# A language-model tower on one core: gate products, residual rows and weight halves, first slots and the last output reordered

### Which function is being tuned?

```python
h = concat(row_emb[rows], col_emb[cols])                    # (4, 512, 192)
x = layernorm(h)
zxbcdt = rmsnorm(x) @ in_proj_W                             # z 384, xs 384, B 128, C 128, dt 1
xBC = silu(causal_dwconv(xBC, conv_w, 4 taps) + conv_b)
dt = softplus(dt + dt_bias);  A = -exp(A_log)
state_t = state * exp(dt * A) + dt * xs (x) B               # scan over the 512 steps
y = state_t . C + xs * D
res = x + rmsnorm(y * silu(z), ssm_norm_w) @ out_proj_W
h = h + gelu(rmsnorm(res, norm2_w) @ mlp_W1) @ mlp_W2
v = layernorm(h)
top = argmax(v @ Wg + bg)                                   # one of 4 experts
out = h + (gelu(v @ W1[top] + b1[top]) @ W2[top] + b2[top])
```

### What was edited?

Four things, all of them in the order of calls or in where a result is put, none in what is computed:

- Gate products: all six parts (and the centring of the gate weight) are issued on GpSimd ahead of the second half's chunk ends; GpSimd then waits until VectorE's masks are made before it scales B and C for the second half.
- Convolution and scan: ScalarE's order in three of the convolution steps is new; the high halves of the MLP weight come earlier on ScalarE; on VectorE the residual rows 1,1 come ahead of the mask, and the low halves come ahead of step 11; on TensorE the turn of the residual rows, the turns of gated tiles and the first MLP products are interleaved otherwise.
- First slots: the first lower parts, the turn of hidden rows, the last ranks and the reading of them are in another order; the last ranks use bank 0.
- Last output: the last slot's down product goes to bank 0 and no longer waits for the sum of the slot before it.

```diff
@@ -304,7 +304,11 @@
 
-            return 1 if q < TB - 1 else 7
+            return 1 if q < TB - 1 else 0
+
+        def down_bank(last_slot):
+
+            return 0 if last_slot else 7
 
@@ -698,15 +702,16 @@
 
+            centre_gate()
             dt_in(0)
...
             link(g.tensor_tensor(scal[:, 3:4], euler[:, 0:1], scal[:, 1:2], ALU.pow))
+            gate_dots(0)
             dt_out(0)
...
             segments(1)
-            centre_gate()
-            gate_dots(0)
+            gate_dots(1)
             for b in range(PAIR):
@@ -717,26 +722,26 @@
             last.then_inc(s["folded_out"], 1)
+            gate_dots(2)
             dt_in(1)
             scale_b(0, 1)
-            gate_dots(1)
+            gate_dots(3)
             dt_out(1)
...
             scale_b(0, 2)
-            gate_dots(2)
+            gate_dots(4)
             segments(3)
             pow_gate(0)
-            gate_dots(3)
+            gate_dots(5)
             for b in range(PAIR, NB):
                 chunk_ends(b)
+            pool.wait_ge(s["lm_ready"], NB)
+            scale_b(1, 0)
             for b in range(PAIR, NB):
                 scale_c(b)
-            scale_b(1, 0)
-            gate_dots(4)
             pow_gate(1)
             scale_b(1, 1)
-            gate_dots(5)
             pow_res(0)
@@ -917,14 +922,18 @@
             for n in range(NB * NCT):
+                if n in (10, 11):
+                    tap(n + 2)
                 if n == 10:
-                    tap(n + 2)
                     decays(1)
+                    xtok(XTOK_STEPS[n])
+                if n == 8:
+                    z_silu(Z_STEPS[n - 1])
                 if n:
...
                     z_silu(0)
-                if n - 1 in Z_STEPS:
+                if n != 8 and n - 1 in Z_STEPS:
                     z_silu(Z_STEPS[n - 1])
@@ -933,9 +942,7 @@
                     square(k - 1)
-                if n == 11:
-                    tap(n + 2)
-                if n in XTOK_STEPS:
+                if n in XTOK_STEPS and n != 10:
                     xtok(XTOK_STEPS[n])
@@ -956,6 +963,7 @@
             keep_turned(5)
+            m1_hi(0)
             xtok(13)
@@ -965,6 +973,7 @@
             keep_turned(7)
+            m1_hi(1)
             xtok(15)
@@ -1008,12 +1017,10 @@
             square(9)
-            m1_hi(0)
             keep_turned(8)
             square(10)
-            m1_hi(1)
+            keep_turned(9)
             square_res(1, 0)
-            keep_turned(9)
             square_res(1, 1)
@@ -1022,19 +1029,19 @@
             keep_turned(11)
+            keep_turned(12)
             gelu_up(0)
...
             square(13)
-            keep_turned(12)
-            gelu_up(2)
-            gelu_up(3)
             square(14)
             keep_turned(13)
-            gelu_up(4)
-            gelu_up(5)
+            gelu_up(2)
             square(15)
             keep_turned(14)
+            gelu_up(3)
+            gelu_up(4)
             keep_turned(15)
+            gelu_up(5)
             first_norm_again(2)
@@ -1461,23 +1468,23 @@
             gate_factors(1)
+            sum_dots()
             gate_and_state(10)
...
             res_stats(0)
+            m1_lo()
             gate_and_state(11)
             residual(1, 0)
-            m1_lo()
+            residual(1, 1)
             gate_and_state(12)
...
             res_scaled(0)
-            residual(1, 1)
             residual(1, 2)
             residual(1, 3)
-            sum_dots()
             gate_and_state(13)
+            gate_factors(2)
+            res_stats(1)
             r_lo(0)
-            res_stats(1)
-            gate_factors(2)
             gate_and_state(14)
@@ -1493,9 +1500,9 @@
                 if q:
-                    second_norm(q - 1)
                     if q == TB - 1:
                         slot_table(0)
+                    second_norm(q - 1)
                     if q == 2:
@@ -1543,7 +1550,7 @@
 
-            def add_h1(j, h, par, first=False):
+            def add_h1(j, h, par, first=False, last_slot=False):
 
@@ -1551,24 +1558,23 @@
                 dve.wait_ge(s["y2_psum"], j + 1)
-                V.tensor_tensor(yo[:, par, :], ps[:, 7, D:2 * D], slot_h[:, par, 0:D], ALU.add
+                V.tensor_tensor(yo[:, par, :], ps[:, down_bank(last_slot), D:2 * D], slot_h[:, par, 0:D], ALU.add
                                 ).then_inc(s["y_part"], 1)
                 dve.wait_ge(s["y_part"], j + 1)
-                V.tensor_tensor(yo[:, par, :], ps[:, 7, 0:D], yo[:, par, :], ALU.add).then_inc(s["yo_ready"], 1)
-
+                V.tensor_tensor(yo[:, par, :], ps[:, down_bank(last_slot), 0:D], yo[:, par, :], ALU.add).then_inc(s["yo_ready"], 1)
+
+            lo_rows(2, 0)
             second_norm(TB - 1)
-            lo_rows(2, 0)
+            hidden_lo(0, 0)
             choose(TB - 1)
             slot_limits(1)
-            hidden_lo(0, 0)
             for j in range(PEELED):
                 lo_rows(j + 3, (j + 1) % 2)
+                hidden_lo(j + 1, (j + 1) % 2)
+                add_h1(j, j // 2, j % 2, j < 2)
                 if j == 0:
...
                     first_slots()
-                hidden_lo(j + 1, (j + 1) % 2)
-                add_h1(j, j // 2, j % 2, j < 2)
-                if j == 0:
                     slot_table(1)
@@ -1587,7 +1593,7 @@
                     hidden_lo(j + 1, (j + 1) % 2)
-                add_h1(j, j // 2, j % 2)
+                add_h1(j, j // 2, j % 2, last_slot=j == SLOTS - 1)
 
@@ -1894,26 +1900,26 @@
             out_proj(1, 1)
+            turn_gated(9)
             scan(12)
-            turn_gated(9)
             out_proj(1, 2)
...
             out_proj(1, 3)
+            scan(13)
             turn_res(0)
-            scan(13)
             turn_gated(11)
+            scan(14)
+            turn_gated(12)
             mlp_up(0)
             mlp_up(1)
-            scan(14)
-            turn_gated(12)
-            mlp_up(2)
-            mlp_up(3)
             scan(15)
             turn_gated(13)
+            mlp_up(2)
+            turn_gated(14)
+            mlp_up(3)
             mlp_up(4)
+            turn_gated(15)
             mlp_up(5)
-            turn_gated(NT - 2)
-            turn_gated(NT - 1)
             pe.wait_ge(s["ld_mlp"], 16)
@@ -1953,18 +1959,19 @@
 
-            def down(j, par, e, first=False):
+            def down(j, par, e, first=False, last_slot=False):
 
                 pe.wait_ge(s["hidT_split"], j + 1)
-                if first:
-                    pe.wait_ge(s["ranks_read"], TB)
-                else:
+                if last_slot:
+                    pe.wait_ge(s["xT_split"], SLOTS)
+                elif not first:
                     pe.wait_ge(s["yo_ready"], j)
+                bank = down_bank(last_slot)
                 for c in range(HT):
                     w = slice(c * P, (c + 1) * P)
-                    mm(ps[:, 7, 0:2 * D], hidT[:, par, 0, w], e2[:, bass.ds(e * E2W + c * 2 * D, 2 * D)],
+                    mm(ps[:, bank, 0:2 * D], hidT[:, par, 0, w], e2[:, bass.ds(e * E2W + c * 2 * D, 2 * D)],
                        start=(c == 0), stop=False)
-                    last = mm(ps[:, 7, 0:D], hidT[:, par, 1, w], e2[:, bass.ds(e * E2W + c * 2 * D, D)],
+                    last = mm(ps[:, bank, 0:D], hidT[:, par, 1, w], e2[:, bass.ds(e * E2W + c * 2 * D, D)],
                               start=False, stop=(c == HT - 1))
@@ -1976,19 +1983,22 @@
             pe.wait_ge(s["hid_ready"], 1)
+            turn_hidden(0, 0, True)
             up(2, 0, expert(2))
-            turn_hidden(0, 0, True)
             for j in range(PEELED):
...
                     up(j + 2, par, expert(j + 2))
+                if j == 1:
+                    pe.wait_ge(s["ranks_read"], TB)
                 turn((j + 3) // 2, 1 - par)
-                if j == 0:
-                    ranks(TB - 1)
                 turn_hidden(j + 1, 1 - par)
                 down(j, par, expert(j), j == 0)
+                if j == 0:
+                    pe.wait_ge(s["xT_split"], AHEAD + 1)
+                    ranks(TB - 1)
             pe.wait_ge(s["table_ready"], 3)
@@ -2003,7 +2013,7 @@
             down(j + 1, 1, expert(j + 1))
-            down(j + 2, 0, expert(j + 2))
+            down(j + 2, 0, expert(j + 2), last_slot=True)
 
...
```

### What did one profiled run look like?

How to read it: one execution, slowest core, us unless ns; L and a number is a source line. 1 busy time by engine, 2 the same in 40 slices (tenths; PEclk the granted TensorE clock), 3 DMA queues, 4 the chain that set the end, 5 groups by cost and what they waited for, 6 DMA issues and landing times.

```text
span 323.4 us, 5852 instructions
## 1 busy us (share of the span) xinstructions
PE 279.9 (87%) x1630; PEld 239.4 (74%) x1631; DVE 218.7 (68%) x604; ACT 171.3 (53%) x352; POOL 161.7 (50%) x203
## 2 busy tenths in 40 slices
PE   0699999869989499579799999998879999999981
PEld 0487877758656377457699898978778899999971
DVE  8786999855996945651157689984788844455540
ACT  1464779987869217455851676341243444445520
POOL 8339956896986808007645106060625533333342
PEclk9999999989999879979899999999999999999997
DMA  4390000000000000300233424022213633222110
GB/s 113 52 280 35 2 1 1 2 0 0 0 2 1 0 2 1 89 10 14 86 97 106 142 65 154 29 99 66 98 49 109 189 88 73 63 74 68 44 49 0
DMA packets 18299, 19.02 MB, mean 59 GB/s; under 512 B 5658, under 2 KB 15383, under 8 KB 18210
## 3 DMA queue, kind: packets, MB, share of 16 engines
q1 hardware_dynamic: 16338, 13.96, 16.4%
q0 software_dynamic: 1936, 4.76, 3.9%
HBM read 13.75 MB, written 6.04 MB: 61 GB/s over the span
## 4 chain that ended last, share of the span: by engine, by line
PE 31%; issue 15%; DVE 8%; POOL 5%; ACT 2%; DMA 2%; SPq 2%; DVEq 0%; POOLq 0%; ACTq 0%
PE ps L1597 26%; PE ps L1952 3%; POOL sorted_rows L697 3%; DMA acc<-sorted_rows 2%; POOL r L689 1%; DVE ex_last L1227 1%; SPq L443 1%; POOL out_h L771 1%; DVE hidT L1543 1%; PE ps L1734 1%; ACT xB L899 1%; PE ps L1841 1%; DVE e1r L1443 1%; ACT junk L881 1%; ACT hidT L1079 0%
## 5 line engine op out<-in xcount | busy, mean ns | idle before, releaser
L1192 DVE SCALAR_TENSOR_TENSOR acc<-ps,convw,acc 128x511 f32<-128x511 f32 (+2 forms) x60 | 44.3, 747 | 6.6 <-ACT acc L840 5.1
L1597 PE MATMUL ps<-e1r,rT 128*128 (+1 forms) x190 | 37.5, 344 | 1.7 <-DVE rT L1437 1.6
L1597 PE MATMUL ps<-e,hidT 128*128 x228 | 37.0, 311 | 1.2 <-DVE acc L1557 1.1
L1597 PEld LDWEIGHTS ps<-e1r,rT 128*128 128x128 f32 (+1 forms) x190 | 30.4, 189 | 6.9 <-issue 2.4
L1597 PEld LDWEIGHTS ps<-e,hidT 128*128 128x128 f32 x228 | 32.9, 190 | 2.2 <-issue 2.1
L1597 PE MATMUL ps<-m,xch 128*128 128x196 f32 x192 | 33.6, 332 | 0.7 <-ACT xch L1002 0.7
L1597 PEld LDWEIGHTS ps<-m,xch 128*128 128x128 f32 x192 | 31.6, 190 | 1.4 <-ACT xch L1002 1.1
L1597 PE MATMUL ps<-rT,m1r 128*128 128x512 f32 x120 | 29.6, 401 | 1.7 <-DVE rT L1323 1.7
L1597 PE MATMUL ps<-uT,winr 128*128 128x512 f32 x100 | 28.0, 414 | 0.5 <-DVE acc L1192 0.5
L771 POOL DMA_INDIRECT out_h<-acc,ids x19 | 18.9, 995 | 18.6 <-DVE acc L1557 17.8
L1002 ACT ACTIVATE xch<-ps 128x512 f32<-128x512 f32 x24 | 14.3, 598 | 26.1 <-PE ps L1597 26.1
(11 more groups left out here) (265 smaller groups left out, 677.9 us busy)
## 6 DMA issues: line engine op xcount, KB each, us to landing
BCz<-in_L_ffn_W SPq DMA_DIRECT2D x4, 576.0 KB, 5.4
acc<-sorted_rows SPq DMA_DIRECT2D x19, 98.0 KB, 2.1
acc<-sorted_rows SPq DMA_DIRECT2D x19, 96.0 KB, 1.9
stg<-in_L_ffn_W SPq DMA_DIRECT2D x4, 384.0 KB, 3.4
stg<-in_L_ffn_W SPq DMA_DIRECT2D x8, 192.0 KB, 4.1
sorted_rows<-sorted_rows SPq DMA_DIRECT2D x4, 194.0 KB, 3.4
m<-in_L_attn_mlp_W SPq DMA_DIRECT2D x1, 576.0 KB, 4.5
stg<-in_L_attn_mlp_W SPq DMA_DIRECT2D x1, 384.0 KB, 4.4
```

The lines of the kernel that those rows point to most:

```text
L1192: ins = V.scalar_tensor_tensor(acc[:, n % 4, d:S], ps[:, n % 3, 0:S - d], convw[:, n % NCT, k:k + 1], acc[:, n % 4, d:S], ALU.mult, ALU.add)
L1597: return T.matmul(o, l, r, start=start, stop=stop)
```

### How fast was the old version?

| what | value |
|---|---|
| time, median of 3 | 324.37 us (323.44 to 324.67) |
| time of the profiled execution | 325.12 us, its span 323.4 us |
| mean granted TensorE clock | 0.967 of full |
| busy: TensorE matmul | 279.9 us (87%) |
| busy: VectorE | 218.7 us (68%) |
| busy: ScalarE | 171.3 us (53%) |
| busy: GpSimd | 161.7 us (50%) |

### What did the forecast say?

The prediction took TensorE's strictly in-order work, standing still for late operands, as the bound. It summed 2.5 + 7 + 3.5 + 1.5 + 1.1 = 15.6 us, less about 2.5: 13 us, so 311.2 us, range 306.5 to 317.5.

### What happened to the run time?

Change in run time: -5.8%.

The kernel after takes 304.20 us (median of 4, 304.05 to 305.74), the kernel before 324.27 us: a ratio of 0.942, with a 95% interval of 0.938 to 0.947, 20.1 us less. The profiled execution took 304.06 us, its span 302.3 us.

A forecast was written before the change was run, and what follows sets the result against it.

The forecast's parts named there:

- the middle: TensorE's waits for the residual behind the weight halves (3.31 us) and its turned copy (1.68): gains of 3.5 and 1.5 us.
- the deduction: About 2.5 us off the sum, for newly appearing waits and two more gate products beside the convolutions on VectorE.
- The masks: After the convolution: moving GpSimd's work away from VectorE's eight mask operations gains 4.5 plus 2.5, 7 us.
- The price of a fallen clock in the middle: Slower matmuls behind the residual and turned-copy waits: no separate term, only 3.5 and 1.5 us for those two places.
- ScalarE's order in the convolution: In the convolution: ScalarE's copy of a transposed tile moves ahead of the silu, against TensorE's 2.70 us wait; 2.5 us.
- The last output: At the last slot: its own bank removes the 1.10 us wait for the sum before it; 1.1 us.
- The first slots: New order there counted as nothing: the second slot table comes from the same VectorE chain, about as late.
- The strongest way to the other side: Gate products slow VectorE's convolutions; ScalarE and TensorE wait for each other, ending at 326 us; chance of slower 0.03.

The follow-up runs named there:

- e1r: Not a run: a buffer, the operand beside rT in the TensorE matmul rows of L1603 (ps<-e1r,rT); no kernel or measured time belongs to it.

### Why the time fell by 20 us and the prediction said 13

The main cause: the kernel is bound by TensorE's in-order stream, and the change closed its long waits between 60 and 158 us, and with them the stretches at the lower clock behind them. One part at a time was put back into the kernel after, and the time rose by 6.6 us with GpSimd's old order (gate products and scaling of C beside VectorE's masks), by 4.3 us with ScalarE's old order in the convolution, and by 8.4 us with the old order of the middle (on ScalarE, VectorE and TensorE, from the second half of the scan to the first part of the MLP). The last output was not put back; the two traces give 1.16 us for it. That is 20.4 us, against 20.1 measured. The match is closer than the numbers deserve: the 4.3 us hold 1.1 us that the kernel before never paid, and the two profiled executions start 2.0 us apart for a reason that is not the change. Behind that start the traces part by 19.1 us: 2.3 in the convolution and 0.5 at the copy `dg` ahead of it, 6.7 at the masks, 8.35 in the middle and 1.16 at the last output.

Forecast were 311.2 us, a range of 306.5 to 317.5, and a chance of 0.93 of faster; measured were 304.2 us. The direction and the mechanism were right, the size was too small and the range too narrow on that side. The forecast was a sum of 15.6 us less 2.5 us. Of the 7.0 us that it fell short, 3.4 are the middle (5 us forecast, 8.4 measured), 2.5 the deduction, and the rest, about 1 us, is no larger than the spread of the start.

- **The masks, 7 us forecast: right.** VectorE's eight mask operations went from 6.79 to 2.20 us and TensorE's wait from 4.83 to 0.65; the traces part by 6.7 us here. With GpSimd's order put back the kernel took 6.6 us more and the masks 6.78 us. The cause argued for, GpSimd's work disturbing VectorE, is shown: with only the wait ahead of the scaling of C taken out, the masks took 4.07 us and the kernel 4.0 us more. So with the products moved, the wait is worth more than half of this gain. What it is worth with the products left in place was not run: GpSimd works in order, so the same wait would have held back the products behind it as well. Single mask operations in the kernel before lasted this long (min/median/max in ns), and the longest runs beside this gate product of GpSimd:

```profile
L1227 DVE SCALAR_TENSOR_TENSOR ex_last<-ex_last,dt,upto x8: 343/897/2267, 104.6 to 110.2; 128x128 f32<-128x128 f32 x8
```

```profile
107.93 2.23 POOL L643 TENSOR_TENSOR dots<-m,wgb 128x768 f32<-128x768 f32 x1
```

  The last mask operation starts at 110.2 us, where the product ends. In the kernel after, with nothing beside them, all eight took 337 to 361 ns; beside the scaling of C (two operations in 2.01 us) the longest took 1,105. So an operation seems to be held until the one of GpSimd is over, and not slowed evenly. The Trainium skill, "SBUF — State Buffer", section "Who interferes with whom", says that a VectorE instruction with two inputs in SBUF contends with a GpSimd instruction that reads SBUF, and that one with at most one SBUF input does not, outside the modes in which VectorE uses both of its port pairs. The traces agree on both: the mask has two such inputs; the convolution's operation has one, beside its input in PSUM, and took 747 ns on average before and 746 ns after, with two more gate products beside it.
- **The price of a fallen clock in the middle, put at nothing: this is the step that failed.** Behind the 4.83 us wait it was priced at 2.5 us, rightly: with that gap filled with five useless products, the second scan product came 2.5 us sooner, and the kernel ran at 0.989 of its time. But for the residual rows and the turned copy the sum took the two waits of 3.31 and 1.68 us and nothing behind them: 5 us. With the middle put back the kernel took 8.4 us more. Two shorter waits of 1.23 and 0.49 us, not in the sum, belong to it, and the kernel after still has 1.2 us of waits there (0.41 and 0.78); that leaves 2.9 us for slow matmuls. The traces show them in two places. Behind the 3.31 us wait (granted clock 0.72 from 136 to 142 us) the products up to the next turn took 5.54 us before, where the same ones take 3.8 by the rows of the kernel after; this loss of 1.6 to 1.8 us stands in each of the four traces that have the wait. At 158 us (granted clock 0.83) 48 records took 9.66 us that take 8.30 now. This second loss of 1.4 us came in the kernel before and with the middle put back, and not in the two kernels with the gap at 107 us filled, with the same waits ahead of it in all four, so it is not a fixed price of those waits; what decides it stays open. The Trainium skill, "TensorE: Matmul & The Clock Gate", section "What's actually happening", says that the array's clock is set by how busy it has been recently. The filled gap agrees with it.
- **2.5 us taken off for new waits and slower convolutions: the second term that was off.** The 15.6 us were already too small. Two more gate products beside the convolution cost 0.25 us, and the waits that appeared are under 0.8 us each up to the experts; what they cost is within the gains by stage above.
- **ScalarE's order in the convolution, 2.5 us forecast: the size right, in part by luck.** The two traces part by 2.34 us there, plus about 0.5 us of a shorter wait for `dg`. The sum counted the wait alone, and here too left out the clock behind it: the wait shrank by 1.94 us (2.70 to 0.76), and the 15 projection records behind it (granted clock 0.72 from 68 to 74 us) by 1.54 us. Of these 3.5 us about 1.1 went again to later stops, a new wait of 0.60 us among them, and the two errors cancelled. Putting the old order back cost 4.3 us, since with the gate products beside it the old order is 1.14 us slower than in the kernel before.
- **The last output, 1.1 us forecast:** 1.16 us (19.91 ahead before it, 21.07 behind; start of the last add less the start of the last wait for rows).
- **The first slots, nothing forecast: right by the traces; this part was not put back alone.** TensorE is 19.91 us ahead when it enters the experts and 19.91 us ahead when the loop begins. The waits only changed places: 1.06 and 1.76 us before, and after it

```profile
216.57 0.18 PE L1603 MATMUL ps<-G,ones_b 128*128 128x4 bf16 x1 [0.89 <-DVE rT L1444]
...
217.35 2.02 PE L1603 MATMUL ps<-e1r,rT 128*128 x10 [0.55 <-issue]
...
223.53 2.02 PE L1603 MATMUL ps<-e1r,rT 128*128 x10 [1.59 <-DVE rT L1444]
```

  as the second table of slots still comes from VectorE, a row of small operations from 218.29 to 222.90 us ahead of the `rT` that TensorE waits for, and the last wait for rows is 0.21 us long. That this chain is the bound there was not tried by itself.
- **The strongest way to the other side, that the convolutions on VectorE would slow and the engines wait for each other:** did not happen, as the 746 ns above and the sum of the parts show.

### What carries over to other kernels?

A wait of the engine that sets the time is to be priced as its length plus the slow stretch behind it, and for every long wait, not just the longest: here 2.5 us behind 4.83, 1.6 to 1.8 behind 3.31 and 1.5 behind 2.70. Behind the shorter waits of this kernel it was 1.4 us or nothing, which belongs in the range and not in the sum. A short operation that takes several times its usual length is a sign to look at what the other engines do at that moment: here a wait put before GpSimd's work, which TensorE did not need yet, was worth 4.0 us. Parts of a reordering are not additive: what one costs can depend on the slack that another has made.

### What was not expected of the hardware?

- Useless work can pay: five extra matmuls in a gap of 4.83 us made the kernel 2.3 us faster, and ten of them, which delayed the next useful product by 3.64 us, made it no slower (323.34 against 324.35 us).
- The start varies from execution to execution: the same look-up products of 36 records took 3.06 us in some and 1.70 in others, which moves all that follows by up to 2.0 us. It looks like the lower clock: the short turns behind them took 0.42 us where the others took 0.27, and 0.42 is also their length at 138 us of the kernel before, where the granted clock is down. But it reads 1.00 from 0 to 30 us in both traces, so the cause stays open. Two traces are better compared from an instruction behind that on.
